# A graph layer's message passing: four comparisons in place of one, 24 row tiles fetched by SyncE, another preparation and tail

### What is the reference?

```python
h = relu(layernorm(x))                        # x: 12500 x 128
C = 0.5 * (cos(edge_weight * pi / 10) + 1)    # 212500 edges, sorted by dst
W = (ssp(edge_attr @ w1 + b1) @ w2 + b2) * C[:, None]   # ssp = softplus - log 2
xp = h @ lin1
msg = xp[src] * W
agg = segment_sum(msg, dst, 12500)
out = x + (ssp(agg @ lin2 + lin2b) @ lin + linb)
```

### What does the change do?

The comparison of a quad becomes four `tensor_scalar` with a sum as second output. SyncE fetches 32 rows a turn, eight row numbers a load, into three buffers: the first tile of 24 quads, and the 20 rows of the last quad. 16 quads instead of 14 are gathered from x, and the ring has 26 buffers. The centering in the preparation is four `tensor_scalar`. The cutoff's square and its complement go from DVE to ACT and, with the sine and the split biases, ahead of the edge quads of the preparation. The last two quads are summed singly in banks of their own; the last chunk starts a step earlier, and the steps of the chunk before it are drawn together.

```diff
-NR = 14
+NR = 16
 def starts(c):
-    return done_by(c) + (6 if done_by(c) % 2 else 7)
+    return done_by(c) + (5 if c == NNC - 1 else 6 if done_by(c) % 2 else 7)
...
-ROWS = 24
+SHORT = NNC - 2
+def at_step(first, short):
+    return {starts(c) + (short if c == SHORT else first): c for c in range(NNC)}
+CLAMP_STEP, LOG_STEP, PLUS_STEP = at_step(1, 0), at_step(1, 1), at_step(2, 1)
+LAST_STEP, ADD_STEP = at_step(3, 1), at_step(4, 2)
+ROWS = 32
 NH = (NCH - 3 - 2) * ROWS // TILE
-HQ = {28 + (j + 1) * TILE * CHQ // ROWS: j for j in range(NH) if ... < NQ - 2}
-NH = len(HQ)
+HQ = {18 + (j + 1) * TILE * CHQ // ROWS: j for j in range(NH) if ... < NQ - 2}
+HQ[NQ - 1] = len(HQ)
+END = (NH - 1) * TILE + quad(NQ - 1)[2]
...
-    XG_N, TB_N, X1_N, OH_N = 24, 4, 4, 6
+    XG_N, TB_N, X1_N, OH_N = 26, 4, 4, 6
+    HT_N = 3
+        def sums(q):
+            if q >= NQ - 2:
+                return PX[q % X1_N][:, 0:WIN]
+            return PA[:, q % 2 * WIN:q % 2 * WIN + WIN]
...
             def fetch(a, b):
-                for n in range(a, b, 4):
+                n = a
+                while n < b:
                     j, p = n // TILE, n % TILE
-                    if p == 0 and j >= 2:
-                        e.wait_ge(s_sc, HAND[j - 2] + 1)
+                    m = min(8 - n % 8, b - n)
+                    if p == 0 and j >= HT_N:
+                        e.wait_ge(s_sc, HAND[j - HT_N] + 1)
                     _, at = nc.values_load_multi_w_load_instructions(
-                        SI[j:j + 1, p:p + 4], ...)
+                        SI[j:j + 1, p:p + m], ...)
                     for i, v in enumerate(at):
-                        e.dma_start(HT[j % 2][p + i:p + i + 1, :], xp[bass.ds(v, 1), :]).then_inc(s_r[j % 2], 16)
+                        e.dma_start(HT[j % HT_N][p + i:p + i + 1, :], xp[bass.ds(v, 1), :]).then_inc(s_r[j % HT_N], 16)
+                    n += m
...
+            def cutoff():                       # ACT, called at c == NNC + 5 of the preparation
...
+                e.activation(CK[:, :], CK[:, :], ACT.Sin, scale=float(np.pi)).then_inc(s_sin, 1)
+                e.wait_ge(s_sin, 1)
+                e.activation(CK[:, :], CK[:, :], ACT.Square).then_inc(s_sin, 1)
+                e.wait_ge(s_sin, 2)
+                e.activation(CC[:, :], CK[:, :], ACT.Copy, scale=-1.0, bias=1.0).then_inc(s_sin, 1)
...
-                    ins = e.tensor_tensor(TB[c % 4]..., source(c)..., MV...to_broadcast(...), ALU.subtract)
+                for k, (o, m) in enumerate(parts(c)):
+                    ins = e.tensor_scalar(TB[c % 4][0:m, o:o + D], source(c)[0:m, o:o + D],
+                                          MV[0:m, QT * c + k, 0:1], None, ALU.subtract)
...
-            e.wait_ge(s_sin, 1)
-            link(e.tensor_tensor(CK[:, :], CK[:, :], CK[:, :], ALU.mult))
-            link(e.tensor_scalar(CC[:, :], CK[:, :], -1.0, 1.0, ALU.mult, ALU.add))
+            e.wait_ge(s_sin, 3)
...
-                    e.tensor_tensor(OH[q % OH_N][0:p, 0:n, :], WI[0:p, 0:WIN].unsqueeze(1).to_broadcast([p, n, WIN]),
-                                    REL[0:p, t0:t0 + n].unsqueeze(2).to_broadcast([p, n, WIN]),
-                                    ALU.is_equal).then_inc(s_oh, 1)
+                    for k in range(n):
+                        ins = e.tensor_scalar(OH[q % OH_N][0:p, k, :], WI[0:p, 0:WIN], REL[0:p, t0 + k:t0 + k + 1], 0.0,
+                                              ALU.is_equal, ALU.add, accum_out=HITS[0:p, q % OH_N * QT + k:q % OH_N * QT + k + 1])
+                    ins.then_inc(s_oh, 1)
+                if i in ADD_STEP and ADD_STEP[i] == SHORT:
+                    plus_x(SHORT)
```

More of the change, by code:

```diff
@@ L49 @@
 AT_STEP = {starts(c): c for c in range(NNC)}
-ROWS = 24
-NH = (NCH - 3 - 2) * ROWS // TILE
-HQ = {28 + (j + 1) * TILE * CHQ // ROWS: j for j in range(NH) if 28 + (j + 1) * TILE * CHQ // ROWS < NQ - 2}
-NH = len(HQ)
-HAND = sorted(HQ)
+SHORT = NNC - 2
[3 more added lines that the diff above has]
+LAST_STEP, ADD_STEP = at_step(3, 1), at_step(4, 2)
 def quad(q):
@@ L64, in quad @@
     return t0, n, last
+ROWS = 32
+NH = (NCH - 3 - 2) * ROWS // TILE
+HQ = {18 + (j + 1) * TILE * CHQ // ROWS: j for j in range(NH) if 18 + (j + 1) * TILE * CHQ // ROWS < NQ - 2}
+HQ[NQ - 1] = len(HQ)
+HAND = sorted(HQ)
+NH = len(HAND)
+END = (NH - 1) * TILE + quad(NQ - 1)[2]
 def gnn_kernel(nc, x, src_t, dst_t, dbase, ew_t, attr_t, w1, b1, w2, b2, lin1, lin2, lin2b, lin, linb, eye, win, due,
@@ L125, in gnn_kernel @@
         HALF = sb("HALF", [128, 1])
+        HITS = sb("HITS", [128, OH_N * QT])
         SI = sb("SI", [NH, TILE], i32)
-        HT = [sb(f"HT{i}", [128, D]) for i in range(2)]
+        HT = [sb(f"HT{i}", [128, D]) for i in range(HT_N)]
         MV = sb("MV", [128, NPT, 2])
@@ L195, in gnn_kernel @@
         s_si = sem("s_si")
-        s_r = [sem(f"s_r{i}") for i in range(2)]
+        s_r = [sem(f"s_r{i}") for i in range(HT_N)]
         s_bq = sem("s_bq")
@@ L211, in rows @@
             if q in HQ and k == 0:
-                return HT[HQ[q] % 2]
+                return HT[HQ[q] % HT_N]
             return XG[q % XG_N][:, k * D:(k + 1) * D]
-        def sums(q):
-            return PA[:, q % 2 * WIN:q % 2 * WIN + WIN]
         def parts(c):
@@ L344, in fetch @@
             def fetch(a, b):
-                for n in range(a, b, 4):
+                n = a
+                while n < b:
                     j, p = n // TILE, n % TILE
-                    if p == 0 and j >= 2:
-                        e.wait_ge(s_sc, HAND[j - 2] + 1)
+                    m = min(8 - n % 8, b - n)
+                    if p == 0 and j >= HT_N:
+                        e.wait_ge(s_sc, HAND[j - HT_N] + 1)
                     _, at = nc.values_load_multi_w_load_instructions(
-                        SI[j:j + 1, p:p + 4], engines=[mybir.EngineType.SP], min_val=0, max_val=NODES - 1,
+                        SI[j:j + 1, p:p + m], engines=[mybir.EngineType.SP], min_val=0, max_val=NODES - 1,
                         skip_runtime_bounds_check_because="src holds node numbers, which are below NODES")
                     for i, v in enumerate(at):
-                        e.dma_start(HT[j % 2][p + i:p + i + 1, :], xp[bass.ds(v, 1), :]).then_inc(s_r[j % 2], 16)
+                        e.dma_start(HT[j % HT_N][p + i:p + i + 1, :], xp[bass.ds(v, 1), :]).then_inc(s_r[j % HT_N], 16)
+                    n += m
             c = r = 0
@@ L357, in _ @@
                 load(k)
-                fetch(min(NH * TILE, (k - AT_N) * ROWS), min(NH * TILE, (k - AT_N + 1) * ROWS))
+                fetch(min(END, (k - AT_N) * ROWS), min(END, (k - AT_N + 1) * ROWS))
                 while c < NNC and (k - AT_N) * CHQ >= starts(c) + 6:
@@ L416, in carry @@
                 ins.then_inc(s_xe, 1)
+            def cutoff():
+                e.wait_ge(s_b3, 1)
+                for k in range(3):
+                    row = slice(32 * k, 32 * k + 1)
+                    e.activation(BP[0][row, :].rearrange("p (n d) -> p n d", d=D),
+                                 B16[k][row, 0:1, :].to_broadcast([1, QT, D]), ACT.Copy).then_inc(s_bq, 1)
+                    e.activation(BP[1][row, 0:D], B16[k][row, 1, :], ACT.Copy).then_inc(s_bq, 1)
+                e.wait_ge(s_cst, 1)
+                e.wait_ge(s_cw, 1)
+                e.activation(CK[:, :], CK[:, :], ACT.Sin, scale=float(np.pi)).then_inc(s_sin, 1)
[3 more added lines that the diff above has]
+                e.activation(CC[:, :], CK[:, :], ACT.Copy, scale=-1.0, bias=1.0).then_inc(s_sin, 1)
+                e.preload_act_table_set("natural_log_exp_and_others")
             for c in range(NPC + 3):
+                if c == NNC + 5:
+                    cutoff()
                 for b in range(len(BATCHES) - 1):
@@ L429, in _ @@
                     carry(c - 3)
[L430 to L439, removed]
             for i in range(STEPS):
@@ L453, in _ @@
                     e.activation(T[:, 0:w], T[:, 0:w], ACT.Ln, scale=0.5, bias=HALF[:, :]).then_inc(s_ln, 1)
-                if i - 1 in AT_STEP:
-                    c = AT_STEP[i - 1]
+                if i in LOG_STEP:
+                    c = LOG_STEP[i]
                     n0, w, _ = nodes(c)
@@ L561, in _, with plus_x @@
             e.wait_ge(s_az, 16)
+            def plus_x(c):
+                n0, w, _ = nodes(c)
+                full = w // TILE
+                e.wait_ge(s_f2, c + 1)
+                e.wait_ge(s_xr[c % XR_N], 16 * (c // XR_N + 1) + (16 if w % TILE else 0))
+                V = XR[c % XR_N][:, 0:full * D]
+                ins = e.tensor_tensor(V, PF[:, 0:full * D], V, ALU.add)
+                if w % TILE:
+                    m = w % TILE
+                    V = XR[c % XR_N][0:m, full * D:full * D + D]
+                    ins = e.tensor_tensor(V, PF[0:m, full * D:full * D + D], V, ALU.add)
+                ins.then_inc(s_fo, 1)
             tail = EDGES - (NT - 1) * TILE
@@ L572, in _ @@
```

(38 more changed lines are left out.)

### What does the profiler show before the change?

The page is one execution under the profiler, slowest core; times in us unless marked ns, Lnnn a source line. Parts: engine busy times, 40 slices in busy tenths (PEclk is TensorE's granted clock), DMA queues, the critical chain, the costliest instruction groups (busy, mean ns, idle before and its releaser), DMA issues.

```text
span 2100.3 us, 44400 instructions
## 1 busy us (share of the span) xinstructions
PE 1355.7 (65%) x12854; PEld 1120.1 (53%) x12855; DVE 1078.4 (51%) x3434; ACT 892.1 (42%) x1524; POOL 1580.5 (75%) x1648
## 2 busy tenths in 40 slices
PE   6567876566656666665665666667566666666665
PEld 5556755455555554554554555555455455555544
DVE  8778854444454444444444544445444444445443
ACT  6675744333343433343443334334433343443342
POOL 7777777777777777777777777777777777777775
PEclk9888988788788778788777778778877888887787
DMA  9623333333333232333232323232323232333321
GB/s 318 236 75 89 79 92 90 80 78 78 78 88 88 69 88 75 83 80 95 66 91 69 87 70 95 72 96 61 96 70 88 69 94 73 88 77 88 95 71 44
DMA packets 114291, 190.00 MB, mean 90 GB/s; under 512 B 32762, under 2 KB 61645, under 8 KB 113921
## 3 DMA queue, kind: packets, MB, share of 16 engines
q0 software_dynamic: 52576, 107.73, 20.7%
q1 hardware_dynamic: 61473, 79.43, 13.0%
HBM read 174.23 MB, written 12.80 MB: 89 GB/s over the span
## 4 chain that ended last, share of the span: by engine, by line
POOL 60%; issue 21%; DVE 5%; PE 5%; DMA 4%; ACT 3%; DVEq 1%; SPq 0%; POOLq 0%; ACTq 0%
POOL XG L392 60%; DMA XG<-xp_scratch,IX 2%; DVE XG L601 2%; PE PW L715 2%; PE PA L728 2%; ACT XG L414 1%; DMA XG<-x,IX 1%; PE PW L712 1%; PE PX L698 1%; DVE OH L588 0%; DVEq L575 0%; PE PX L659 0%; ACT TB L453 0%; DVE SCR L482 0%; DMA AG<-x 0%
## 5 line engine op out<-in xcount | busy, mean ns | idle before, releaser
L392 POOL DMA_INDIRECT XG<-xp_scratch,IX x1587 | 1519.1, 957 | 483.9 <-issue 475.6
L601 DVE SCALAR_TENSOR_TENSOR XG<-PW,CC,XG 128x128 f32<-128x128 f32 x1643 | 462.7, 344 | 826.7 <-DMA XG<-xp_scratch,IX 821.6
L449 ACT ACTIVATE TB<-PX 128x512 f32<-128x512 f32 x416 | 243.7, 586 | 1059.2 <-PE PX L698 1059.2
L712 PE MATMUL PW<-BPB,ones 128*128 128x512 bf16 x416 | 182.7, 439 | 664.7 <-DVE XG L601 650.8
L715 PEld LDWEIGHTS PW<-W,TB 128*128 128x128 f32 x3322 | 545.5, 234 | 19.2
L715 PE MATMUL PW<-W,TB 128*128 128x128 f32 x3322 | 549.5, 320 | 0.0
L712 PEld LDWEIGHTS PW<-BPB,ones 128*128 128x128 bf16 x416 | 41.0, 98 | 778.1 <-issue 761.0
L728 PE MATMUL PA<-OH,XG 128*64 128x64 f32 x6572 | 322.5, 271 | 0.0
L728 PEld LDWEIGHTS PA<-OH,XG 128*64 128x64 f32 x6572 | 290.3, 182 | 34.9 <-issue 24.0
L453 ACT ACTIVATE TB<-TB,HALF 128x512 f32<-128x512 f32 x416 | 299.7, 721 | 13.5
L571 DVE SCALAR_TENSOR_TENSOR TB<-PX,TB 128x512 f32<-128x512 f32 x416 | 282.8, 680 | 18.6 <-ACT TB L453 18.1
(11 more groups left out here) (77 smaller groups left out, 454.1 us busy)
## 6 DMA issues: line engine op xcount, KB each, us to landing
AT<-attr_t SPq DMA_DIRECT2D x206, 200.0 KB
HT<-xp_scratch SPq DMA_DIRECT2D x2304, 0.5 KB
XG<-xp_scratch,IX POOLq DMA_INDIRECT x1587
AG<-zero SPq DMA_DIRECT2D x1, 6400.0 KB, 22.3
xp_scratch<-XG SPq DMA_DIRECT2D x24, 256.0 KB, 3.7
XR<-x SPq DMA_DIRECT2D x24, 256.0 KB, 4.8
out<-XR SPq DMA_DIRECT2D x24, 256.0 KB, 2.6
AG<-x SPq DMA_DIRECT2D x11, 512.0 KB, 10.8
```

The source lines that it names most:

```text
L392: e.indirect_dma_start(XG[q % XG_N][0:p, k * D:(k + 1) * D], None, xp, bass.IndirectOffsetOnAxis(ap=IX[0:p, t0 + k:t0 + k + 1], axis=0)).t ...
L449: e.activation(T[:, 0:w], PX[q % X1_N][:, 0:w], ACT.Abs).then_inc(s_ab, 1)
L601: ins = e.scalar_tensor_tensor(out=G, in0=PW[q % 2][0:p, k * D:(k + 1) * D], scalar=CC[0:p, t0 + k:t0 + k + 1], in1=G, op0=ALU.mult, op1=A ...
L712: e.matmul(P[0:p, 0:n * D], ones[:, 0:p], BP[0][:, 0:n * D], start=True, stop=False, skip_group_check=True)
```

### What were the times without the change?

| | before |
|---|---|
| profiled execution, its own time | 2102.08 us |
| span of its trace | 2100.3 us |
| GpSimd busy | 1580.5 us (75%) |
| PE busy | 1355.7 us (65%) |
| DVE busy | 1078.4 us (51%) |
| ACT busy | 892.1 us (42%) |
| chain that ended last | POOL 60%, issue 21% |
| SyncE's wait at L349, for the sums that free a row buffer | 371.9 us in 15 waits |

### What did the forecast say?

The prediction took GpSimd's gathers to bound the kernel from 81 to 2083 us. From 2105 us it took 9 us for fewer gathers, 8 us for contention and 4 us for the tail: 2084 us, range 2074 to 2095.

### Faster or slower?

Faster: a run takes 1.6% less time than it did.

The changed kernel takes 2069.79 us, the median of 8 runs (2069.05 to 2071.43), beside 2102.91 us of the kernel before in as many runs: a ratio of 0.9843, with a 95% interval of 0.9833 to 0.9854.

The account below looks back on a forecast made before the run.

Parts of the forecast that it names:

- fewer gathers: GpSimd's gathers: 1643 become 1636 as SyncE fetches more first tiles and the last 20 rows; 8.8 us saved.
- contention: Gathers slowed by a running comparison, some 20 us in all: earlier loop start and shorter comparisons give back 8 us.
- the tail: From the last full gather's start to L2's last matmul, 10.3 us: about 4 us go.
- The pace is GpSimd's: GpSimd bounds the kernel from 81 to 2083 us, about 1.26 us a gather, never waiting longer for anything else.
- It could collide just as often: Caveat on the 8 us of contention: a 128x64 comparison with a sum, shown nowhere, might collide with gathers as often.
- DVE's extra work costs nothing: DVE, half idle beside GpSimd: work moved counts only if it delays a gather or stands behind the last one.
- SyncE: SyncE's 32 rows cost 17.1 us, a turn 18.8 us; fits GpSimd's 19.8 us for 16 tiles, 3% to spare.

### Why was the prediction wrong?

It forecast 2084 us, 2074 to 2095 us, as 9 us for fewer gathers, 8 us for less contention and 4 us for the tail. The kernel took 2069.79 us. The direction was right, and so was the engine that sets the pace. The term for contention was too small by far, and its reason, shorter comparisons, was not what happened: the four take 0.87 us together, where the one took 0.42 us. The sum also started from 2105 us, a median of three runs; eight runs gave 2102.91 us, so 2 of the 14 us by which it missed are in its start.

**The pace is GpSimd's: right.** In both traces it goes from gather to gather with 0.30 us between. The 1495 gathers after 185 us come every 1.2485 us, and before every 1.2584 us.

**Contention, said to be 8 us: this is the step that failed.** Gathers that wait for DVE are the main cause of the gain: what late gathers took over 944 ns, the median, fell from 29.6 to 6.8 us between the two traces, and two parts put back alone cost about 18 us. The comparison with two tensors from SBUF held up 110 gathers of the loop by 14.7 us in all; with the one large comparison put back into the changed kernel it took 12.5 us more, and with only the four comparisons put into the kernel before it took 12.8 us less. The centering, with two tensor inputs as well, held up 25 gathers of the preparation by 7.9 us, and put back alone it cost 5.6 us. The prediction saw the meeting of a comparison and a late gather, then took "part" of 20 us without counting. The trace held the count: no gather after 185 us was late but under a comparison, so a comparison that does not collide takes away all of it. It also took the 20 us from the gathers from xp alone and left out those from x, whose mean of 1092 ns over 944 ns was another 8.3 us for 56, mostly under the centering, which got no term at all.

**"It could collide just as often": it meets as often and does not collide.** With the four comparisons and their sums 297 gathers started under one, and none was late. Two things had changed at once, the cut in four and the kind of operand; four comparisons with two tensor inputs took 2079.24 us and made 81 gathers late, where one large comparison took 2082.25 us, so the cut gives about 3 us of it. The operands decide: one tensor and a scalar a row. Two inputs of which one lies in PSUM do no harm either: of 286 gathers of the kernel before that started under the addition to the accumulator (a tensor_tensor) or a scalar_tensor_tensor of the loop, begun at least 0.04 us ahead and ended over 0.15 us in, none was late. That agrees with the Trainium skill, "SBUF — State Buffer", section "Who interferes with whom", by which a DVE instruction with two SBUF inputs contends with a GpSimd instruction that reads SBUF, and one with a single SBUF input outside the two-port modes doesn't. The gather reads its row numbers (IX) from SBUF; that this read, at its start, is what waits fits the times and was not tried by itself. The same section of the Trainium skill infers that tensor_tensor leaves descriptor generation alone. Here it delayed 110 of these GpSimd gathers, all at their start; 251 gathers of the kernel before in which the comparison began 0.05 to 0.9 us after their start were all on time, so for the rest of a gather nothing here contradicts the inference.

**The sum as second output: worth 1 us at most here.** Without it the kernel took 2070.61 us, within the scatter, and 26 gathers were late by 0.9 us in all. The rule of that section of the Trainium skill, that tensor_scalar may take both ports but not in the form that writes its accumulator, agrees in kind: none late with the sum, 26 without, and there 277 comparisons were held up until a gather was done. The longer one-input instructions of the changed kernel's preparation show that one input is no licence. A cast over 1661 columns ended 0.55 us into a gather and made it 0.41 us late:

```profile
116.68 1.16 DVE L575 CAST REL<-DI 128x1661 f32<-128x1661 int32 x1
117.29 1.35 POOL L411 DMA_INDIRECT XG<-xp_scratch,IX  x1 [0.30 <-issue]
```

**DVE's extra work costs nothing: right.** DVE is busy 200.9 us more, off the path.

**Fewer gathers, said to be 8.8 us for seven: nearly right.** Six of them lie before the last full gather and are worth 7.5 us at 1.25 us each; with SyncE's share put back to 24 rows a turn the kernel took 6.8 us more. The seventh, the last 20 rows, belongs to the tail.

**The tail, said to be 4 us: right in size.** 3.7 us less stand after the start of the last full gather, the last 20 rows among them, so gathers and tail together were counted about 1.6 us too high. The tail was not undone alone; its number is read from the two traces.

**SyncE, said to take 17.1 us for 32 rows and 18.8 us a turn: too high, and on the safe side.** It takes 16.1 and 17.9 us. In the changed kernel SyncE holds 22% of the chain that ended last, and with fewer rows its share there is 0% and the kernel 6.8 us slower: the chain follows who released whom last, and where GpSimd was never held up, a share in it is no price.

Put back one by one, comparisons, centering and SyncE's share account for 24.9 of the 33.1 us. The tail is 3.7 us of the rest by the traces. Late gathers under other long instructions of the start fell only from 6.5 to 6.0 us. The three parts are larger by the traces than by the runs (15.3, 7.1 and 7.5 us beside 12.5, 5.6 and 6.8), and the kernel before took 0.9 to 1.7 us less beside the runs with a part put back than beside the changed kernel, so each of these differences is uncertain by 1 or 2 us. The earlier loop start and the two more ring buffers were not tried alone; the sum of 34.0 of 34.3 us in the traces leaves them next to nothing.

### What carries over to other kernels?

Where GpSimd's gathers set the pace, list those over the median time and what DVE ran at their start, and price that by count, on every line that gathers. Give DVE one SBUF tensor and a scalar a partition instead of two SBUF tensors, even if that takes more instructions and more of DVE's time, and keep long one-input instructions out of the gathers' way. A transfer that an idle queue can take is worth the pacing engine's period for one, as long as that queue's turn stays shorter than the pace.

### What was not expected of the hardware?

A gather is late only by what is left of DVE's work some 0.12 us after its start: 0.22 us where the comparison ended 0.34 us in, 0.39 us where the centering ended 0.51 us in. In the kernel before, a comparison that began 0.05 us or more after the gather's start cost it nothing, however long both ran on together. With four two-tensor comparisons in a row that no longer held: a gather that met the first was in some cases late until the last had ended, 0.49 us in the worst case.

Who is first decides, and near a tie either may lose. In the kernel before, 16 comparisons that began from 0.035 us ahead of a gather's start to 0.022 us after it left the gather on time; they took 0.43 to 0.49 us themselves instead of 0.42 us. Four that began 0.001 to 0.022 us ahead held the gather up instead, by 0.27 to 0.29 us.

A tensor_scalar without the sum lost more, later in the gather: begun 0.49 to 0.69 us in, it took up to 0.47 us instead of 0.25 us. The two-tensor comparison, begun there, took its usual 0.42 us, and the form with the sum its 0.27 us.

DVE's scalar_tensor_tensor, with one tensor input from PSUM and one from SBUF, 743.7 us busy in the changed kernel (460.4 and 283.3 us), made no gather of the loop late.
